# Latent keys of both token halves side by side, and earlier rows of maxima, in a fused attention and expert layer

## The edit

The latent keys now use all 128 partitions: tokens 0 to 511 on partitions 0 to 63, tokens 512 to 1023 on 64 to 127. `wkvd` and `gkv` are loaded twice, once for each half, and a two-column tile `halves` replaces the column of ones. "kvt" and "std" become one item each that writes both halves to one bank; "kc" and "v" become items of two banks, one for each half. The reduction that ends a group's maxima becomes an item "rmax" of its own at the head of a slot, and the rows, the "sums", the items of the output projection and the router move by one or two slots; the exponential of the router goes one or two slots behind the step it follows. The items of the next image are set anew over slots 14 to 27 of the expert part. GpSimd now does a slot's items before the adds of the experts, which come one slot later, and the semaphore of the rope moves is split into one for queries and one for keys.

```diff
-USES = {"pair": 2, "stats": 0, ...
+USES = {"pair": 2, "kc": 2, "v": 2, "rmax": 0, "stats": 0, ...
+    if kind == "kc":
+        R.wait(pe, L, ("std",))
+        cols = slice(item[1] * P, (item[1] + 1) * P)
+        outs = [ring_write(pe, L, R, item, c) for c in range(2)]
+        for c in range(2):
+            rows = slice(KVR * c, KVR * c + KVR)
+            pe.matmul(outs[c], L.wkvd[rows, 0, cols], L.kvt[rows, :], start=True, stop=True).then_inc(S[R.filled], 1)
+        return
+    if kind == "v":
+        R.wait(pe, L, ("std",))
+        outs = [ring_write(pe, L, R, item, c) for c in range(2)]
+        for t in range(2):
+            tokens = slice((2 * item[1] + t) * P, (2 * item[1] + t + 1) * P)
+            for c in range(2):
+                rows = slice(KVR * c, KVR * c + KVR)
+                mm = pe.matmul(outs[c][:, t * C:(t + 1) * C], L.kvt[rows, tokens], L.wkvd[rows, 1, :], start=True, stop=True)
+                if t:
+                    mm.then_inc(S[R.filled], 1)
+        return
...
+    elif kind == "kvt":
+        R.wait(pe, L, ("ht", 1, CH - 1))
+        for k in range(CH):
+            for c in range(2):
+                mm = pe.matmul(out[KVR * c:KVR * c + KVR, :], L.wkvs[:, k, :], L.ht[:, k, half(c)], start=(k == 0),
+                               stop=(k == CH - 1))
...
-        for t in range(NT):
-            mm = pe.matmul(out[:, t:t + 1], L.kvsq[t // 4][:, t % 4 * P:(t % 4 + 1) * P], L.ones64[:, :], start=True, stop=True)
+        for t in range(4):
+            mm = pe.matmul(out[:, 2 * t:2 * t + 2], L.kvsq[:, t * P:(t + 1) * P], L.halves[:, :], start=True, stop=True)
...
     elif kind == "std":
-        c = item[1]
         pe.wait_ge(S["f_ks"], 1)
         for t in range(4):
-            mm = pe.matmul(out[0:KVR, t * P:(t + 1) * P], L.kstd[:, 4 * c + t:4 * c + t + 1].broadcast_to([P, KVR]),
-                           L.ident[:, :], start=True, stop=True)
+            for c in range(2):
+                mm = pe.matmul(out[KVR * c:KVR * c + KVR, t * P:(t + 1) * P],
+                               L.kstd[:, 4 * c + t:4 * c + t + 1].broadcast_to([P, KVR]), L.ident[:, :], start=True, stop=True)
...
+    elif kind == "rmax":
+        g = item[1]
+        R.wait(v, L, ("pair", g, *PAIRS[1][-1]))
+        v.tensor_reduce(L.mxf, L.mx1[:, g, :, :], AX.X, ALU.max).then_inc(S["c_mf"] if g else S["f_mf"], 1)
     elif kind == "row":
         g, c = item[1:]
-        if c:
-            R.wait(v, L, ("pair", g, *PAIRS[1][-1]))
-            v.tensor_reduce(L.mxf, L.mx1[:, g, :, :], AX.X, ALU.max).then_inc(S["c_mf"] if g else S["f_mf"], 1)
...
     elif kind == "kc":
-        h, c = item[1:]
-        src = ring_read(act, L, R, item)
-        nc.scalar.copy(L.ck[:, h, half(c)], src).then_inc(read, 1)
+        for c in range(2):
+            src = ring_read(act, L, R, item, c)
+            nc.scalar.copy(L.ck[:, item[1], half(c)], src).then_inc(read, 1)
...
     (attend_slots)
-    for s, row in ((14, (2, 0)), (18, (3, 0)), (22, (1, 1)), (30, (2, 1)), (38, (3, 1))):
+    for s, g in ((21, 1), (29, 2), (37, 3)):
+        slots[s][0].insert(0, ("rmax", g))
+    for s, row in ((13, (2, 0)), (17, (3, 0)), (21, (1, 1)), (29, (2, 1)), (37, (3, 1))):
         slots[s][2].append(("row", *row))
...
-        slots[last + 3][2].append(("sums", m))
-    slots[28][1].append(("tr", 0, 0))
...
-    slots[33][1].append(("xn", 0))
-    slots[34][1].extend([("tr2", 0, 0), ("tr2", 0, 1)])
-    slots[35][1].append(("tm", 0, 0))
-    slots[36][1].extend([("tm", 0, 1), ("tlo", 0, 0)])
-    slots[37][1].extend([("tlo", 0, 1), ("lg", 0), ("chain", 0, 1), ("chain", 0, 2), ("exp", 0)])
+        slots[last + 2][2].append(("sums", m))
+    slots[26][1].append(("tr", 0, 0))
...
+    slots[31][1].append(("xn", 0))
+    slots[33][1].extend([("tr2", 0, 0), ("tr2", 0, 1)])
+    slots[34][1].append(("tm", 0, 0))
+    slots[35][1].extend([("tm", 0, 1), ("tlo", 0, 0)])
+    slots[36][1].extend([("tlo", 0, 1), ("lg", 0), ("chain", 0, 1), ("chain", 0, 2)])
+    slots[38][1].append(("exp", 0))
...
     (expert_slots)
-    at(8, ("tr2", 1, 0), ("tr2", 1, 1))
...
-    at(11, ("tlo", 1, 1), ("lg", 1), ("chain", 1, 1), ("chain", 1, 2), ("exp", 1))
+    at(9, ("tr2", 1, 0), ("tr2", 1, 1))
...
+    at(12, ("tlo", 1, 1), ("lg", 1), ("chain", 1, 1), ("chain", 1, 2))
+    at(14, ("exp", 1))
...
-    at(54, ("out", 1))
+    at(54, ("rmax", 0), ("out", 1))
...
-    at(14, ("kvt", 0), ("qct", 0))
-    at(15, ("kvt", 1), ("qct", 1))
-    at(16, ("sum",), ("qc", 0, 0))
-    at(17, ("rope", 0), ("qc", 0, 1))
-    at(18, ("rope", 1))
-    at(19, ("std", 0))
-    at(20, ("std", 1))
-    at(21, ("rope", 2), ("kc", 0, 0))
-    at(22, ("rope", 3), ("kc", 0, 1))
-    at(23, ("qc", 1, 0), ("kc", 1, 0))
-    for k in range(4):
-        at(24 + k, ("rope", 4 + k), ("v", k))
+    at(14, ("kvt",), ("qct", 0))
+    at(15, ("sum",), ("qct", 1))
+    at(16, ("qc", 0, 0), ("qc", 0, 1))
+    at(17, ("std",))
+    at(18, ("v", 0))
+    at(19, ("v", 1))
+    at(20, ("rope", 0), ("qc", 1, 0))
+    at(21, ("rope", 1))
+    at(22, ("rope", 2), ("qc", 1, 1))
+    at(23, ("kc", 0))
+    at(24, ("rope", 3))
+    at(25, ("rope", 4))
+    at(26, ("rope", 5))
+    at(27, ("rope", 6), ("rope", 7))
+    at(37, ("kc", 1))
     for k, p in enumerate(PAIRS[0]):
         at(28 + k, ("pair", 0, *p))
...
-    at(37, ("qc", 1, 1), ("kc", 1, 1))
...
     (all_images, gpsimd)
-                    if q % NE and q < NQ - 1:
-                        add(q)
+                    for item in eslots[img][q]:
+                        item_pool(g, L, RE[img], item)
+                    if q and (q - 1) % NE:
+                        add(q - 1)
```

More of the change, by code:

```diff
@@ L98, in build @@
         L.maskd = sb("maskd", [P, HALF])
-        L.ones64 = sb("ones64", [KVR, 1])
+        L.halves = sb("halves", [P, 2])
         L.wqs = sb("wqs", [P, CH, QR])
@@ L104, in build @@
         L.wqc = sb("wqc", [QR, NH * HD])
-        L.wkvd = sb("wkvd", [KVR, 2, C])
+        L.wkvd = sb("wkvd", [P, 2, C])
         L.neg1 = sb("neg1", [1, P])
-        L.gkv = sb("gkv", [KVR, 1])
+        L.gkv = sb("gkv", [P, 1])
         L.wos = sb("wos", [P, CH, C])
@@ L159, in build @@
         L.names_b = ["e_l1", "e_gelu", "e_l2", "e_gb0", "e_gb1", "e_gb2", "e_gb3", "e_gy", "e_add", "e_xb", "e_nx", "e_nm",
[L160 to L161 removed]
+                     "e_nst", "e_nr", "e_nn", "f_p", "f_v", "f_a", "f_sq", "f_sh", "f_rt", "f_add", "f_ks", "f_mf", "f_mq0", "f_mk0", "f_mq1",
+                     "f_mk1", "f_cq", "f_ck", "f_cc", "f_ng", "f_row00", "f_row01", "f_row10", "f_one"] \
             + [f"d1_{x}" for x in routing[:-1]]
@@ L260, in place @@
         L.gy = self.take("rest", 3, HALF)
-        L.kvt = self.take("rest", T)[0:KVR]
+        L.kvt = self.take("rest", HALF)
+        self.take("rest", HALF)
         part = self.take("rest", HALF)
@@ L264, in place @@
         L.junk_b = [part, self.take("rest", HALF)]
-        L.kvsq = [a[0:KVR] for a in L.junk_b]
+        L.kvsq = L.junk_b[0]
         L.gt = [gt0, L.junk_b[0]]
@@ L304, in prologue @@
         ] + [(w1t[FD * k:FD * k + FD, :, :], e.w1.rearrange("e d i -> d e i")) for k in range(3)] \
-            + [(e.b2c[FD * k:FD * k + FD, :], e.b2.rearrange("e o -> o e")) for k in range(4)]
+            + [(e.b2c[FD * k:FD * k + FD, :], e.b2.rearrange("e o -> o e")) for k in range(4)] \
+            + [(e.wkvd[KVR * k:KVR * k + KVR, n, :], w) for k in range(2) for n, w in enumerate((e.w_kdec, e.w_vdec))] \
+            + [(e.gkv[KVR * k:KVR * k + KVR, :], e.g_kv.rearrange("(p o) -> p o", o=1)) for k in range(2)]
         with nc.Block() as block:
@@ L343, in _ @@
                                 base=0, pattern=[[-1, P]], channel_multiplier=1).then_inc(e.s_c, 1)
-            consts = 6 + NE + 2
+            consts = 5 + NE + 2
             @block.scalar
@@ L387, in _ @@
                                        op0=ALU.add, op1=ALU.mult).then_inc(e.s_pv, 1)
+                v.tensor_reduce(e.halves[:, :], e.ident[:, :].rearrange("p (c k) -> p c k", c=2), AX.X,
+                                ALU.add).then_inc(e.s_pv, 1)
 def load_next(sp, L, n):
@@ L444, in rope_of @@
     return r // 4, r // 2 % 2, r % 2
-USES = {"pair": 2, "stats": 0, "xn": 0, "tlo": 0, "chain": 0, "exp": 0}
+USES = {"pair": 2, "kc": 2, "v": 2, "rmax": 0, "stats": 0, "xn": 0, "tlo": 0, "chain": 0, "exp": 0}
 READER = {kind: "a" for kind in ("qct", "qc", "kc", "v", "tr", "tm")}
@@ L524, in item_matmuls @@
             mm = pe.transpose(out[:, t * P:(t + 1) * P], L.xn[:, 4 * c + t, j * P:(j + 1) * P], L.ident[:, :])
-    elif kind in ("qct", "kvt"):
+    elif kind == "qct":
         c = item[1]
         R.wait(pe, L, ("ht", c, CH - 1))
-        w, rows = (L.wqs, P) if kind == "qct" else (L.wkvs, KVR)
         for k in range(CH):
-            mm = pe.matmul(out[0:rows, :], w[:, k, :], L.ht[:, k, half(c)], start=(k == 0), stop=(k == CH - 1))
+            mm = pe.matmul(out, L.wqs[:, k, :], L.ht[:, k, half(c)], start=(k == 0), stop=(k == CH - 1))
```

(119 more changed lines are left out.)

7 lines of the change are left out of this document (2 added, 5 removed).

## What the kernel has to compute

```python
h = _layernorm(x) * (1 + ca) + sa
kv_c = h @ W_kv                                    # 64 latent channels
kv_c = kv_c * rsqrt(mean(kv_c * kv_c, -1) + EPS) * g_kv
q_c = h @ W_q                                      # 128 channels
k_content, v = heads(kv_c @ W_kdec), heads(kv_c @ W_vdec)      # 16 heads of 16
q_content = heads(q_c @ W_qdec)
q_rope, k_rope = rope(heads(q_c @ W_qrope)), rope(heads(h @ W_krope))   # 16 heads of 32
attn = softmax(causal(concat(q_content, q_rope) @ concat(k_content, k_rope).T * scale))
x = x + ga * (attn @ v) @ W_o
t = ((_layernorm(x) * (1 + cb) + sb) @ Wm + bm).reshape(-1, 32)  # 8 tokens of 32 per row
w = softmax(t @ expert_emb); topw, topi = top_k(w, 2)            # 16 experts
eo = gelu(t @ W1 + b1) @ W2 + b2                                 # all 16 experts are computed
x = x + gb * (sum of the two chosen eo, weighted by topw) @ Wo + bo
```

## The kernel as it stood

| what | value |
|---|---|
| time, median of 2 runs | 3231.88 us (3225.2 to 3238.55) |
| the profiled execution's own time | 3266.89 us |
| its span, 51509 instructions | 3264.8 us |
| PE (TensorE matmul) busy | 3001.5 us, 92% |
| DVE (VectorE) busy | 1887.9 us, 58% |
| ACT (ScalarE) busy | 1808.7 us, 55% |
| POOL (GpSimd) busy | 1307.0 us, 40% |
| mean granted TensorE clock | 0.955 of full speed |

### Its profile

How to read it: one execution, slowest core, us unless ns; L and a number is a source line. 1 busy time by engine, 2 the same in 40 slices (tenths; PEclk the granted TensorE clock), 3 DMA queues, 4 the chain that set the end, 5 groups by cost and what they waited for, 6 DMA issues and landing times.

```text
span 3264.8 us, 51509 instructions
## 1 busy us (share of the span) xinstructions
PE 3001.5 (92%) x16524; PEld 1307.6 (40%) x16524; DVE 1887.9 (58%) x4658; ACT 1808.7 (55%) x2146; POOL 1307.0 (40%) x1356
## 2 busy tenths in 40 slices
PE   3489999999999999989999999998999999999999
PEld 1234444434443344443444444443444434443333
DVE  3557456666566465564665745666456655566453
ACT  0044667446654557545575455744667446664577
POOL 1142364324652245522455135442364313652254
PEclk8699899999999899999999989999899989999999
DMA  4120434204431234303343033420444104431243
GB/s 97 38 56 5 107 107 106 52 24 117 122 83 30 56 101 123 91 5 81 98 117 79 1 98 100 114 63 6 106 108 106 51 20 114 120 89 34 56 114 97
DMA packets 175716, 252.40 MB, mean 77 GB/s; under 512 B 50661, under 2 KB 82293, under 8 KB 175357
## 3 DMA queue, kind: packets, MB, share of 16 engines
q1 hardware_dynamic: 175456, 249.12, 29.5%
HBM read 159.00 MB, written 12.63 MB: 53 GB/s over the span
## 4 chain that ended last, share of the span: by engine, by line
PE 81%; DVE 6%; issue 2%; SPq 1%; DMA 1%; ACT 1%; POOL 1%; POOLq 0%; ACTq 0%
PE ps L1164 17%; PE ps L1201 16%; PE ps L1219 15%; PE ps L1185 8%; PE ps L516 7%; PE ps L538 3%; PE ps L589 2%; PE ps L600 2%; PE ps L540 2%; PE ps L619 2%; PE ps L530 2%; SPq L845 1%; DMA wide<-front 1%; DVE front L645 1%; PE ps L563 1%
## 5 line engine op out<-in xcount | busy, mean ns | idle before, releaser
L1283 ACT ACTIVATE rest<-ps 128x1024 f32<-128x1024 f32 x1024 | 992.6, 1022 | 403.0 <-PE ps L1201 401.0
L1265 ACT ACTIVATE rest<-ps 128x1024 f32<-128x1024 f32 (+3 forms) x768 | 608.6, 810 | 689.7 <-PE ps L1164 677.4
L1370 POOL TENSOR_TENSOR rest<-rest 128x512 f32<-128x512 f32 x480 | 629.6, 1312 | 781.5 <-DVE rest L1319 776.3
L1201 PE MATMUL ps<-wide,w1s 98*128 98x512 f32 x2048 | 633.2, 430 | 30.1 <-ACT rest L1283 30.1
L642 DVE CUSTOM_DVE_ANT_0 rest<-ps,maskd 128x128 f32<-128x128 f32 (+3 forms) x1024 | 462.3, 489 | 297.5 <-PE ps L516 290.7
L1360 POOL TENSOR_SCALAR_AFFINE_SELECT rest<-rest 128x256 f32<-128x256 f32 x512 | 206.6, 411 | 963.1 <-ACT rest L1265 937.9
L1319 DVE SCALAR_TENSOR_TENSOR rest<-ps,b2c,wide 128x512 f32<-128x512 f32 x512 | 383.4, 749 | 314.2 <-PE ps L1219 289.3
L1219 PE MATMUL ps<-rest,w2s 128*32 128x512 f32 x4096 | 558.4, 618 | 0.6 <-ACT rest L1283 0.6
L1201 PEld LDWEIGHTS ps<-wide,w1s 98*128 98x128 f32 x2048 | 345.7, 192 | 526.4 <-ACT rest L1283 335.5
L1164 PE MATMUL ps<-wide 49*128 49x512 f32 (+3 forms) x2304 | 511.6, 538 | 21.3 <-DMA wide<-front 20.3
L645 DVE TENSOR_REDUCE front<-ps 128x1 f32<-128x512 f32 x512 | 329.8, 686 | 140.6 <-PE ps L516 134.6
(11 more groups left out here) (134 smaller groups left out, 2367.5 us busy)
## 6 DMA issues: line engine op xcount, KB each, us to landing
wide<-gate_rows SPq DMA_DIRECT2D x1024, 128.0 KB, 2.7
wide<-front SPq DMA_DIRECT2D x480, 64.0 KB, 2.0
wide<-front SPq DMA_DIRECT2D x192, 128.0 KB, 2.3
ao<-in_x SPq DMA_DIRECT2D x16, 512.0 KB, 4.8
heads<-front SPq DMA_DIRECT2D x64, 128.0 KB, 2.4
xs<-in_x SPq DMA_DIRECT2D x16, 512.0 KB, 5.1
out<-xs SPq DMA_DIRECT2D x16, 512.0 KB, 3.5
wide<-ao SPq DMA_DIRECT2D x96, 64.0 KB, 2.3
```

Of the source, the lines that this page charges most:

```text
L1201: mm = pe.matmul(bank(2 * (u % 2) + k), L.w1s[:, e, :], L.x2[:, c, 4 * j + 2 * p + k, :], start=True, stop=True)
L1265: nc.scalar.activation(L.pt[:, u % PTS, :, f:HALF], L.ps[:, 2 * (u % 2):2 * (u % 2) + 2, 0:HALF - f], ACT.Exp, scale=SCALE).then_inc(S["c_ ...
L1283: nc.scalar.activation(L.hm[:, u % HM, :], bank(2 * (u % 2), 2), ACT.Gelu).then_inc(S["e_gelu"], 1)
L1370: g.tensor_tensor(dst, dst, L.gy[:, k % GY, :], ALU.add).then_inc(S["e_add"], 1)
```

## Timing with the edit

The kernel now needs 3.7% less time.

The changed kernel takes 3125.33 us (median of 11 runs, 3111.68 to 3130.56). The kernel before, run beside it, takes 3236.11 us (median of 10, 3225.2 to 3272.55). The ratio is 0.9633 with a 95% interval of 0.9599 to 0.9666: faster by 3.7%, about 111 us. The profiled executions took 3266.89 us before and 3122.77 us after, so the two traces lie 144 us apart.

A forecast was written before the change was run, and what follows sets the result against it. The prediction took TensorE to set the pace. Savings of 60 us of matmul work and 48 us of waits, 108 us together, against 24 us of new waits, gave 3148 us, range 3090 to 3212 us.

The forecast's parts named there:

- The matmul term: In the next image's latent keys, "kc" falls 17 us, "v" 16, "kvt" 15, "sum" and "std" 12 together: 60 us.
- The wait term: TensorE's waits at row transposes (47 us), second norm's transposes (most of 12.9), gelu (12) go: 72 us, a third returning.
- The 24 us set against new waits: Two-bank items put four copies into one ScalarE slot, and ropes crowd into slots 20 to 27: 24 us more.
- the slower case: If rope and adds saturate GpSimd, first maxima's matmuls wait 16 us more per image (7): about 3238 us; chance 0.07.

## Review

### Why the prediction was right, and its size too small

The forecast took 84 us (60 of matmul work and 48 of waits, less 24 of new waits) off the 3232 us measured before it and gave 3148 us. The kernel takes 3125 us, 111 us less than the 3236 us that the kernel before took beside it.

**The main cause** is that TensorE sets the pace and that the latent keys' matmuls now run in pairs: 66.0 us less matmul time between the traces (135.7 to 69.7 us). With these matmuls issued twice the kernel takes 56.4 us more for 56.6 us more of them, with every large wait unchanged. With the new layout but the rows, sums and router in their old slots it takes 3199.85 us at a mean granted clock of 0.954, where the kernel before takes 3266.51. The second cause is the earlier work on VectorE, above all the row of maxima: with its last reduction alone put back behind the slot's other items the kernel takes 57.6 us more than with the whole change. The parts do not add up, as the clock is another one in each arrangement: by the medians the layout alone gives only 34 to 43 us.

The clock is a small part of the 111 us. At the same mean clock of 0.966 the kernel before took 3229.62 us and the changed one 3130.56, 99 us less, which is close to 66.0 us of matmul time and 31.7 us less idle time in the traces. That leaves about 12 us for the clock, as an estimate.

**The matmul term (60 us)** held. From the rows of before it took 17 us for "kc", 16 for "v", 15 for "kvt" and 12 for "sum" and "std"; the traces show 17.3, 17.6, 14.5 and 16.6. Scaling "kc" by the score matmuls, which already used two bands of partitions, was the right row to take. The Trainium skill, page "TensorEngine Tiling (Array Packing)", section "Theoretical Speedup", gives up to 2x for a dimension of at most 64; the trace agrees, with 35.4 us falling to 18.1 for the 64 "kc" matmuls.

**The wait term (72 us taken away, a third of it coming back)** held only in its first half, and in part for another reason. The waits at the rows (47.1 us), the second norm's transposes (12.9) and gelu (19.3) went, and 17.1 us at the rows' DMA that the forecast had not counted: 96 us. But idle time fell by only 31.7 us, so two thirds came back. The largest new waits are 22.0 us at the masked maxima, where the second norm now stands in front of them on VectorE for 3.32 us, 5.7 at the plain maxima, 12.2 at the first projection of the latent keys and 10.2 at the first matmuls behind the second norm.

Of these three waits, only the one at the rows is shown to have gone for the forecast's reason. For the transposes the forecast gave no reason (the change moves them one slot further behind the norm), and gelu's wait it put down to the later exponential. With both put back alone, the transposes wait 2.6 us and gelu holds TensorE up for 10.2 us, as in the change. The transposes' wait fell with GpSimd's new order, to which the forecast gave no value: VectorE's norm had waited 21.6 us for GpSimd before, and in no later trace. The gelu wait is back (30.7 us) only when the rows, sums and whole router go to their old slots; which of these moves took it away stays open.

**The 24 us set against new waits** stood on the wrong engines. ScalarE's copies of the two-bank items hold TensorE up for 3.2 us in all (1.3 and 0.7 behind "v", 0.6 and 0.6 behind "kc"). GpSimd, which the slower case had saturated by ropes and adds (by the forecast's own terms it makes 3236 us, not the 3238 stated), is busy for 21.63 of 28.00 us where the ropes are crowded, and TensorE for all of them (busy us of PE, PEld, DVE, ACT, POOL, then the clock):

```profile
1534.00:1562.00 28.00, 28.00 (x133) 11.70 (x132) 16.29 (x30) 18.96 (x25) 21.63 (x17) 1.00 0.41 110
```

The sum of the two, 48 - 24 = 24 us, is close to the 31.7 us of the traces by luck: 72 us taken away against 96 measured, and 48 us come back against 65.

**The step that failed is that a wait was priced at its own length**, with nothing for the clock behind it. The clock is about half of the 27 us by which the forecast was short (111 less 84); the matmul term (6 us) and the idle time (8 us) are the rest. Between the traces, matmuls with the same work take 46.1 us less, because TensorE spends some 100 us less at 1.2 GHz. The trace of before was an execution at a low clock (0.955; others of the same kernel went from 0.954 to 0.966, and from 3266.51 to 3229.62 us) and lies 31 us above its median, so for the medians some 15 us are left, as an estimate. With the late reduction put back, 22.9 us of idle time came with 33.3 us of slower matmuls. How much of these 33.3 us the waits caused is not shown: with the router's exponential and transposes put back, the same matmuls took 16.7 us more with 8.1 us less idle time.

### What to carry to other kernels

Where TensorE is busy all the time, matmuls of at most 64 rows or columns are worth pairing: their saving could be read here from a group that was already paired in the same trace, and at the same mean clock it came off the end one for one. A short reduction that TensorE needs belongs at the head of VectorE's list for the slot, since here 0.18 us of work stood behind five steps of another chain; and whatever is moved up in its place should not stand ahead of the next thing that TensorE waits for. A wait can cost more than its idle time, as the matmuls behind it may run at half the clock; here the same wait was followed by a slow stretch in some images and by none in others, so allow for a range. Compare executions at the same mean clock, and medians of several runs: the two single traces differ by 144 us here, the medians by 111.

### What the runs showed of the hardware

Three waits of 1.5 to 2.5 us stood at a fall to 1.2 GHz, in a TensorE that was busy for about 80% of the stretch up to the fall (11.74 of 14.30 us, 10.27 of 13.20, 14.59 of 18.00): at an idle 2.53 us the granted clock then was 0.50 for over 13 us, at 2.40 us for over 9 us, and at 1.53 us for over 16 us. In the first of these stretches eight score matmuls took 3.8 us; at 2.4 GHz eight of the same shape take 2.0 us. In the stretches at 0.50 the engine was again busy for 89 to 99% (11.89 of 13.30 us, 9.47 of 9.60, 15.96 of 16.40), so the lower clock outlasts the wait.

The length of the wait alone does not decide it. In the changed kernel the wait of 2.40 us for the masked maxima leaves the clock at 1.00 in the second image and goes with 9.60 us at 0.50 in the fourth.

The kernel before ran at mean clocks of 0.954 to 0.966 on one chip and its time moved by 37 us with them. With the new layout alone the clock was 0.952 to 0.954 and with the whole change 0.966 to 0.973. What sets the clock of an execution of the same kernel was not tried.
